# A vision tower with an LSTM and a routed FFN: scheduling the row transfers to the experts by halves of a token

## The chip, the cores and the metric

The kernel runs on one core of a Trainium2 chip. The metric is the device time of one execution in microseconds; for the kernel before, three runs gave 708.48, 709.62 and 711.95 us, median 709.62.

## What is computed

The reference, cut to what matters (x is 128 images of 3 x 224 x 224, HID = 128, 65 tokens an image, 16 experts):

```python
h = tokens(x)                                  # 64 patches by a 2352 x 128 projection, a class token, times pos_embed
h = h + lstm(layernorm(h))                     # 65 steps, one after the other, 4 gates of 128, batch 128
xt = layernorm(h).reshape(-1, 128)             # 65 * 128 = 8320 rows
probs = softmax(xt @ router_w.T + router_b)
topk_p, topk_i = lax.top_k(probs, 2)           # two experts for each row
out = sum over the two chosen experts e of  gate_e * (gelu(xt @ w1[e].T + b1[e]) @ w2[e].T + b2[e])
return h + out
```

## The kernel before

**Stages.** A token is one position for all 128 images, so each token is one row on each of the 128 partitions. One loop over slots (`slots`, L287) drives all engines: each engine runs `step(n)` for n = -5 and up, and from n = 61 on also `tile(n - 64)`, the expert tiles. Slots 0 to 64 are the 65 steps of the recurrence, and around each step the kernel does the patch projection of a token three slots ahead (TensorE L1114, with `xlo` on DVE, L752, and `xhi` on ACT, L515), layer norms, the routing of finished tokens and the loading of the expert weights, one piece a slot. From slot 64 (AHEAD) on come the 80 expert tiles of 256 rows, some 3 us each. At the end the results are read back and summed with the gates.

**The row transfers.** After the recurrence has given token t, ACT writes its normalized row to `pay[:, t % 24]` (L562). Tokens are routed in ten groups (`SIZES`, L50: six of 8, then 6, 4, 4, 3). When a group is routed, GpSimd (POOL) copies its two row numbers per token and partition to `slot_own` (L1058) and the tags to `pay` (L1062), and then sends each token twice, once for each of its two experts (choice 0 and choice 1), to the DRAM array `sent`: two indirect DMAs of 128 rows (L1070). Each token so has two halves. The expert tiles read `sent` with plain DMAs of SyncE (L460). POOL issues 65 x 2 = 130 such sends.

**The order on POOL.** All of this is one queue in program order. `step` of POOL (L1038) does in slot n: the lower half of the weight piece n - 1 (`ex_lo`, L1046, which waits for ACT's `ex_raw`, L576); `power(n)`, which is `rstd = veps ** -0.5` (L1082; it waits for DVE's `veps`, L710); where a group is ready, the two copies; and then the sends that the schedule puts on this slot. For n > 64, `power(n)` comes behind the sends. From tile 0 on, POOL also sends back each tile's results (L1092).

**Who waits for it.** `rstd` is waited for by DVE's `shift` (L722) and `xn` (L731), which stand ahead of the new hidden state (L736 to L742) and of `xlo` on DVE. `shift` is waited for by ACT's `pay` (L562). TensorE transposes `xn` (L1185) in the middle of the projection, so a late `rstd` holds it too. The buffers of `pay` are reused after 24 tokens: ACT (L561) and POOL (L1061) then wait for the sends of the token before, and SyncE waits for the last 24 tokens of the first six groups ahead of the first tile (L449) and for the last 24 of all ahead of tile 32 (L452).

**The schedule.** `send_slots` (L350) is worked out when the program is built. It goes through the tokens in order; a token may go no earlier than the slot after its group is ready (`routed(g) + 1`: slots 18, 26, 34, 42, 47, 55, 59, 63, 68 and 73); `room` says how many tokens a slot still takes. Before token 24 that is one a slot; then one and two in turn, and two from slot 64 on:

```python
if room == 0:
    n, room = n + 1, (2 if (n % 2 and n < AHEAD - 4) or n >= AHEAD else 1) if t >= STARTS[3] else 1
```

Worked out, the sends (halves) a slot are: 2 in slots 18 to 43; 4, 2, 4, 2, 4, 2, 4, 2, 4 in slots 44 to 52; none in 53 and 54; 2, 4, 2, 4, 2, 4, 2 in 55 to 61; 2 in 62, 63 and 64; 4, 4, 2 in 65 to 67; 2, 4, 2 in 68 to 70; 2, 4 in 73 and 74.

Of the kernel before, what the change touches and what calls it, by code (L numbers as in the profile page):

```python
# [33 lines left out]
E, FF = 16, 512  # L34
# [4 lines left out]
CAP = TOKENS + ROWS  # L39
# [15 lines left out]
AHEAD = 64  # L55
assert EARLY <= -(-(2 * P * sum(SIZES[:EARLY_GROUPS]) - E * (ROWS - 1)) // ROWS)
NX = 4
NPOS = 4
NP = 24
NO_ROW = float(1 << 20)  # L60
CT = 5

# [22 lines left out]
def tower(nc, x, w, w_rest, cls, pos, w_ih, w_hh, b_ih, b_hh, rw, rb, we, b1, b2, const, out):  # L85
# [3 lines left out]
    with ctx:  # L89
        def sb(name, shape, dt=F32):  # L90
            return ctx.enter_context(nc.sbuf_tensor(name, shape, dt))

        def sem(name):
            return ctx.enter_context(nc.semaphore(name))


        sent = nc.dram_tensor("sent", [E * CAP + ROWS, ROW], F32, kind="Internal").ap()
# [53 lines left out]
        ynT = sb("ynT", [HID, 2, B])  # L151
        pay = sb("pay", [P, NP, ROW])

# [15 lines left out]
        slot_own = sb("slot_own", [P, 4, 2, UG], I32)  # L169
# [85 lines left out]
        yn_done = sem("yn_done")  # L255
# [3 lines left out]
        ids_done = sem("ids_done")  # L259
        sent_done = [sem(f"sent_done{i}") for i in range(NP)]  # L260
        ex_in = [sem(f"ex_in{i}") for i in range(4)]
# [12 lines left out]
        tagged, dst_done = sem("tagged"), sem("dst_done")  # L274
# [11 lines left out]
        STARTS = np.cumsum([0] + SIZES).tolist()  # L286
        def slots(step, tile, steps_first=False):  # L287

            for n in range(-5, AHEAD + TILES_B + 4):
                if n <= AHEAD or steps_first:  # L290
                    step(n)
                if n >= AHEAD - 3:
                    tile(n - AHEAD)
                if n > AHEAD and not steps_first:
                    step(n)
# [8 lines left out]
        def place(t):  # L304

            g = max(i for i in range(GROUPS) if STARTS[i] <= t)
            return g, t - STARTS[g]
# [30 lines left out]
        def ready(g):  # L338

            return pieces_at(g) + slots_taken(g)  # L340

        def routed(g):

            return ready(g) + (1 if g < THIN else 0)
# [5 lines left out]
        def send_slots():  # L350

            slots, n, room = {}, 0, 0
            for t in range(T):
                first = routed(place(t)[0]) + 1
                if first > n:
                    n, room = first, 1
                if room == 0:
                    n, room = n + 1, (2 if (n % 2 and n < AHEAD - 4) or n >= AHEAD else 1) if t >= STARTS[3] else 1
                slots.setdefault(n, []).append(t)
                room -= 1  # L360
            return slots

        PLAN_A, PLAN_B = ready(EARLY_GROUPS - 1), ready(GROUPS - 1)
# [2 lines left out]
        def through(eng, s, t):  # L366
            eng.wait_ge(s, (t + 1))

        def norms(n):

            there = [k for k, t in ((0, n + 2), (1, n - 1)) if 0 <= t <= T - 1]
            return slice(there[0], there[-1] + 1) if there else None

        def normed(n):

            return (n + 3)
# [5 lines left out]
        def rows_sent(eng, t):  # L382
            eng.wait_ge(sent_done[t % NP], (t // NP + 1) * 32)

# [6 lines left out]
        def _(sp):  # L391
# [51 lines left out]
            def step_b(n):  # L443
                j = n + 3
                if 0 <= j <= TILES_B - 1:
                    if j == 0:
                        sp.wait_ge(tok_done, (T - 1 - 3))
                        sp.wait_ge(lo_done, (T - 1 - 3))
                        for t in range(STARTS[EARLY_GROUPS] - NP, STARTS[EARLY_GROUPS]):  # L449
                            rows_sent(sp, t)  # L450
                    if j == EARLY:
                        for t in range(T - NP, T):  # L452
                            rows_sent(sp, t)
# [43 lines left out]
        def _(act):  # L497
# [27 lines left out]
            def step(n):  # L525
# [31 lines left out]
                if t >= 0:  # L557

                    through(act, shift_done, t)
                    if t >= NP:  # L560
                        rows_sent(act, t - NP)  # L561
# [66 lines left out]
        def _(dve):  # L628
# [9 lines left out]
            dve.wait_ge(setup_dve, 1)  # L638
            dve.memset(pad[:, :, HID:HID + 1], NO_ROW)
            dve.wait_ge(setup_act, 2)  # L640
# [393 lines left out]
        @block.gpsimd  # L1034
        def _(pool):
            sends = send_slots()

            def step(n):  # L1038
                piece = n - 1
                if 0 <= piece <= PIECES - 1:  # L1040

                    through(pool, ex_hi_done, piece)
                    flat_hi = ex_hi[:, :, :, :].rearrange("p e m f -> p (e m f)")
                    flat_lo = ex_lo[:, :, :, :].rearrange("p e m f -> p (e m f)")
                    here = bass.ds(piece * PIECE, PIECE)
                    pool.tensor_tensor(flat_lo[:, here], ex_raw[:, piece % 4, :], flat_hi[:, here],  # L1046
                                       ALU.subtract).then_inc(ex_lo_done, 1)
                both = norms(n)
                if both and n <= AHEAD:
                    power(n, both)  # L1050
                for g in range(GROUPS):
                    if routed(g) + 1 == n:
                        pool.wait_ge(r_dve, (g + 1) * R)
                        if g >= 4:
                            for k in range(STARTS[g - 4], STARTS[g - 3]):
                                rows_sent(pool, k)
                        m, a = SIZES[g], STARTS[g] % NP
                        pool.tensor_copy(slot_own[:, g % 4, :, 0:m], slotf[:, :, 0:m]).then_inc(ids_done, 1)  # L1058
                        for k in range(STARTS[g], STARTS[g + 1]):
                            if k >= NP:  # L1060
                                rows_sent(pool, k - NP)  # L1061
                        pool.tensor_copy(pay[:, a:a + m, HID:ROW], tag[:, STARTS[g]:STARTS[g + 1], :]  # L1062
                                         ).then_inc(tagged, 1)
                for t in sends.get(n, ()):
                    g, col = place(t)
                    pool.wait_ge(ids_done, (g + 1))
                    through(pool, tagged, g)
                    through(pool, yn_done, t)
                    for k in range(2):
                        pool.indirect_dma_start(  # L1070
                            sent, bass.IndirectOffsetOnAxis(ap=slot_own[:, g % 4, k, col:col + 1], axis=0),
                            pay[:, t % NP, :], None, bounds_check=E * CAP - 1, oob_is_err=False
                        ).then_inc(sent_done[t % NP], 16)
                if both and n > AHEAD:
                    power(n, both)

            def power(n, both):

                pool.wait_ge(veps_done, normed(n))
                if n - 1 >= 1:  # L1080
                    through(pool, yn_done, n - 2)
                pool.tensor_tensor(rstd[:, both], veps[:, both],  # L1082
                                   cst[:, C_POW:C_POW + 1].to_broadcast([P, both.stop - both.start]),
                                   ALU.pow).then_inc(rstd_done, 1)

            def step_b(n):
                j = n - 3
                if 0 <= j <= TILES_B - 1:
                    through(pool, dst_done, j)
                    through(pool, y_done, j)  # L1090
                    for k in range(HALVES):
                        pool.indirect_dma_start(back, bass.IndirectOffsetOnAxis(ap=dsti[j % NO][:, k:k + 1], axis=0),  # L1092
                                                yo[j % NO][:, k, :], None, bounds_check=2 * TOKENS - 1,
                                                oob_is_err=False).then_inc(y_out[j % NO], 16)

            slots(step, step_b, steps_first=True)

        @block.tensor
# [236 lines left out]
```

## Time and profile before

| | us |
|---|---|
| three runs: lowest, median, highest | 708.48, 709.62, 711.95 |
| the profiled execution | 707.47 |
| its span, first to last instruction | 705.7 |
| busy in the span: PE (TensorE) / DVE / ACT / POOL | 624.5 / 574.8 / 489.5 / 416.9 |
| recurrence, first to last tanh of the cell | 28.4 to 405.5 |
| indirect sends to the experts, POOL, 130 | 151.7 |

Times in the rows below are in microseconds from the start of the span. In a timeline a row is: start, duration, engine, line of the kernel, operation, output <- input, shapes, count, and in brackets the idle time of the engine just ahead of it and what ended that. A send (`DMA_INDIRECT`) is busy on POOL while its descriptors are written, not while the data moves.

### The profile page before, as it was taken

How to read it: one execution, taken by the hardware profiler on the slowest of the kernel's cores; microseconds unless marked ns; L12 is line 12 of the kernel's file. 1: busy time of each engine (PE TensorE's matmuls, PEld its weight loads, DVE VectorE, ACT ScalarE, POOL GpSimd, SP SyncE). 2: the span in 40 equal slices, each digit the busy share in tenths (PEclk: the TensorE clock that was granted, in tenths of full speed). 3: DMA queues.
4: the chain of work that ended last, by engine and by line, in shares of the span. 5: the costliest groups of instructions: out<-in, count | busy, mean ns of one | idle time of the engine just before them, and what ended most of it. 6: DMA issues, size and time to landing. Idle time of an engine off the chain costs nothing.

```text
span 705.7 us, 25142 instructions
## 1 busy us (share of the span) xinstructions
PE 624.5 (89%) x7952; PEld 588.4 (83%) x7952; DVE 574.8 (81%) x1839; ACT 489.5 (69%) x1335; POOL 416.9 (59%) x446
## 2 busy tenths in 40 slices
PE   3999999999999999999989678998999999999400
PEld 3999999999999999999989567787788899988300
DVE  4687888888888888878998878887788888888487
ACT  4466666666666667666655577787788888888465
POOL 0122222587776776888477777777766666666500
PEclk9999999999999999999999989999999999999855
DMA  8887777788888888878773233455443333333198
GB/s 319 294 276 246 246 245 241 252 268 267 262 272 256 285 270 262 257 262 271 245 235 99 69 88 107 118 148 150 148 118 104 107 107 103 108 114 82 32 372 328
DMA packets 72189, 141.72 MB, mean 201 GB/s; under 512 B 13111, under 2 KB 55683, under 8 KB 63871
## 3 DMA queue, kind: packets, MB, share of 16 engines
q1 hardware_dynamic: 62416, 121.69, 54.2%
q0 software_dynamic: 9280, 17.21, 6.8%
q8 instruction: 70, 1.15, 0.6%
q10 hardware_dynamic: 366, 1.21, 0.5%
q14 instruction: 57, 0.46, 0.2%
HBM read 116.35 MB, written 25.66 MB: 201 GB/s over the span
## 4 chain that ended last, share of the span: by engine, by line
PE 28%; DVE 6%; DMA 5%; issue 5%; SPq 2%; ACT 2%; POOL 2%; POOLq 0%; ACTq 0%; DVEq 0%
PE bank L1269 12%; PE bank L1286 12%; DMA patches<-back 3%; PE bank L1243 2%; DMA patches<-sent 1%; POOL sent L1070 1%; DVE patches L963 1%; ACT patches L623 1%; DVE h L1031 0%; DVE patches L979 0%; ACT bank L587 0%; SPq L459 0%; ACT patches L596 0%; SPq L440 0%; SPq L441 0%
## 5 line engine op out<-in xcount | busy, mean ns | idle before, releaser
L1092 POOL DMA_INDIRECT back<-patches x160 | 156.4, 978 | 68.1 <-issue 56.5
L1114 PE MATMUL bank<-ws,patches 128*128 128x128 f32 (+1 forms) x1408 | 175.2, 281 | 11.9 <-DMA patches<-in_x 11.9
L1114 PEld LDWEIGHTS bank<-ws,patches 128*128 128x128 f32 (+1 forms) x1408 | 165.9, 195 | 12.1 <-issue 9.3
L1070 POOL DMA_INDIRECT sent<-pay,slot_own x130 | 151.7, 1167 | 39.2 <-issue 36.8
L587 ACT ACTIVATE bank<-bank,b1s 128x256 f32<-128x256 f32 x320 | 130.8, 454 | 43.7 <-PE bank L1269 43.4
L963 DVE TENSOR_TENSOR patches<-bank,patches 128x512 f16<-128x512 f32 x160 | 109.5, 685 | 30.6 <-ACT patches L596 23.5
L532 ACT ACTIVATE gate<-bank,lbias 128x128 f32<-128x128 f32 x260 | 74.1, 367 | 82.6 <-PE bank L1129 82.6
L1286 PE MATMUL bank<-ex_hi,patches 128*128 x1280 | 111.5, 219 | 5.2 <-DVE patches L979 4.5
L1269 PE MATMUL bank<-patches,ex_hi 128*128 128x256 f16 x640 | 111.6, 276 | 3.8 <-issue 2.0
L1082 POOL TENSOR_TENSOR rstd<-veps,cst 128x2 f32<-128x2 f32 (+1 forms) x68 | 57.0, 838 | 93.5 <-DVE veps L710 93.5
L596 ACT ACTIVATE patches<-bank 128x512 f16<-128x512 f32 x160 | 97.9, 613 | 0.0
L1286 PEld LDWEIGHTS bank<-ex_hi,patches 128*128 128x128 f16 x1280 | 86.4, 98 | 10.4 <-issue 7.9
L1114 PE MATMUL bank<-whi,xhi 128*128 128x128 f16 x512 | 89.1, 219 | 0.0
L1114 PE MATMUL bank<-wlo,xhi 128*128 128x128 f16 x512 | 89.0, 219 | 0.0
L1114 PE MATMUL bank<-whi,xlo 128*128 128x128 f16 x512 | 89.0, 219 | 0.0
L1269 PE MATMUL bank<-patches,ex_lo 128*128 128x256 f16 x320 | 88.1, 275 | 0.0
L1286 PE MATMUL bank<-ex_lo,patches 128*128 x640 | 88.0, 219 | 0.0
L515 ACT ACTIVATE xhi<-patches 128x512 f16<-128x512 f32 x128 | 80.7, 633 | 1.7 <-DMA patches<-in_x 1.7
L752 DVE TENSOR_TENSOR xlo<-patches,xhi 128x1024 f16<-128x1024 f32 x64 | 78.0, 1219 | 0.1
L1046 POOL TENSOR_TENSOR ex_lo<-ex_raw,ex_hi 128x256 f16<-128x256 f32 x64 | 48.7, 761 | 48.2 <-ACT ex_raw L576 47.4
L1269 PEld LDWEIGHTS bank<-patches,ex_hi 128*128 x640 | 56.0, 98 | 22.9 <-issue 12.6
L1114 PEld LDWEIGHTS bank<-whi,xhi 128*128 128x128 f16 x512 | 51.0, 100 | 0.0
(139 smaller groups left out, 1405.3 us busy)
## 6 DMA issues: line engine op xcount, KB each, us to landing
patches<-in_x SPq DMA_DIRECT2D x64, 1152.0 KB
patches<-sent SPq DMA_DIRECT2D x80, 130.0 KB
patches<-back SPq DMA_DIRECT2D x13, 640.0 KB, 6.5
ex_raw<-in_we SPq DMA_DIRECT2D x64, 128.0 KB
patches<-in_b SPq DMA_DIRECT2D x80, 64.0 KB
posr<-in_pos SPq DMA_DIRECT2D x65, 64.0 KB
out_tower<-h SPq DMA_DIRECT2D x13, 320.0 KB, 5.4
back<-patches POOLq DMA_INDIRECT x160
```

Of the source, the lines that this page charges most:

```text
L515: return act.activation(xhi[r][:, a:b, :], xraw[q][:, a:b, :], ACT.Copy)
L532: last = act.activation(gate[:, GATE_AT[g], :], ps_gate[n % 2][:, g * B:(g + 1) * B], ACT.Tanh, bias=lbias[:, 2, g:g + 1], scale=(1.0 if g ...
L587: last = act.activation(up[:, cols], up[:, cols], ACT.Gelu, bias=b1s[:, bass.ds(e * FC + 2 * half + i, 1)], scale=1.0 / E_SCALE)
L596: act.activation(hhi[n % 4][:, half * 512:(half + 1) * 512], ps_up(n, half)[:, :], ACT.Copy).then_inc(hhi_done, 1)
L752: dve.tensor_tensor(xlo[r][:, :, :], xraw[q][:, 0:KS, :], xhi[r][:, :, :], ALU.subtract).then_inc(lo_done, 1)
L963: dve.tensor_tensor(hlo[n % 4][:, cols], ps_up(n, half)[:, :], hhi[n % 4][:, cols], ALU.subtract).then_inc(hlo_done, 1)
L1070: pool.indirect_dma_start(sent, bass.IndirectOffsetOnAxis(ap=slot_own[:, g % 4, k, col:col + 1], axis=0), pay[:, t % NP, :], None, bounds_ ...
L1082: pool.tensor_tensor(rstd[:, both], veps[:, both], cst[:, C_POW:C_POW + 1].to_broadcast([P, both.stop - both.start]), ALU.pow).then_inc(rs ...
L1092: pool.indirect_dma_start(back, bass.IndirectOffsetOnAxis(ap=dsti[j % NO][:, k:k + 1], axis=0), yo[j % NO][:, k, :], None, bounds_check=2 ...
L1114: last = pe.matmul(bank_of, l, w_, start=(c == KS and k == 0), stop=(c == KS - 1 and k == 2))
L1269: last = pe.matmul(ps_up(n, half)[:, i * ROWS:(i + 1) * ROWS], w1, r, start=(k == 0), stop=(k == 2))
L1286: last = pe.matmul(ps_down(j)[:, a * HID:(a + 1) * HID], h, w2, start=(c == 0 and k == 0 and a == 0), stop=(c == FC - 1 and k == 2), skip_ ...
```

## The change

Only the schedule of the sends and the loop that issues them change. The schedule now goes by halves of a token: `room` counts sends. A slot in which a group becomes ready takes 3; the next ones take 2 up to slot 39, 3 up to slot 63 and 4 from there on. The two halves of a token may so fall into two slots; the waits for the row numbers, the tags and the row stand ahead of the first half only.

```diff
+SENDS = 3
+SENDS_FEW = 40
...
             for t in range(T):
-                first = routed(place(t)[0]) + 1
-                if first > n:
-                    n, room = first, 1
-                if room == 0:
-                    n, room = n + 1, (2 if (n % 2 and n < AHEAD - 4) or n >= AHEAD else 1) if t >= STARTS[3] else 1
-                slots.setdefault(n, []).append(t)
-                room -= 1
+                for choice in range(2):
+                    first = routed(place(t)[0]) + 1
+                    if first > n:
+                        n, room = first, SENDS
+                    if room == 0:
+                        n, room = n + 1, 2 if n < SENDS_FEW else SENDS if n < AHEAD else 4
+                    slots.setdefault(n, []).append((t, choice))
+                    room -= 1
...
-                for t in sends.get(n, ()):
+                for t, choice in sends.get(n, ()):
                     g, col = place(t)
-                    pool.wait_ge(ids_done, (g + 1))
-                    through(pool, tagged, g)
-                    through(pool, yn_done, t)
-                    for k in range(2):
-                        pool.indirect_dma_start(
-                            sent, bass.IndirectOffsetOnAxis(ap=slot_own[:, g % 4, k, col:col + 1], axis=0),
-                            pay[:, t % NP, :], None, bounds_check=E * CAP - 1, oob_is_err=False
-                        ).then_inc(sent_done[t % NP], 16)
+                    if choice == 0:
+                        pool.wait_ge(ids_done, (g + 1))
+                        through(pool, tagged, g)
+                        through(pool, yn_done, t)
+                    pool.indirect_dma_start(
+                        sent, bass.IndirectOffsetOnAxis(ap=slot_own[:, g % 4, choice, col:col + 1], axis=0),
+                        pay[:, t % NP, :], None, bounds_check=E * CAP - 1, oob_is_err=False
+                    ).then_inc(sent_done[t % NP], 16)
```

Worked out, the sends a slot become: 3 in slots 18, 26 and 34, 2 in 19 to 24, 27 to 32 and 35 to 40, 1 in 25, 33 and 41; 3 in 42 to 51, 2 in 52, none in 53 and 54; 3 in 55 to 64; 4, 2, 0 in 65 to 67; 3, 4, 1 in 68 to 70; 3, 3 in 73 and 74.

## Rows read from the trace of the kernel before

**Rows 1.** The page: busy time of the engines, and the group of the sends.
```profile
PE 624.5 (89%) x7952; PEld 588.4 (83%) x7952; DVE 574.8 (81%) x1839; ACT 489.5 (69%) x1335; POOL 416.9 (59%) x446
...
L1070 POOL DMA_INDIRECT sent<-pay,slot_own x130 | 151.7, 1167 | 39.2 <-issue 36.8
```
**Rows 2.** Windows, slots 42 to 53 and 55 to 61: length, busy PE, PEld, DVE, ACT, POOL; clock.
```profile
269.50:342.64 73.14, 70.28 (x917) 68.93 (x916) 62.51 (x222) 48.29 (x146) 56.80 (x61) 1.00 0.82 262
349.43:395.97 46.54, 42.50 (x540) 40.75 (x538) 40.97 (x162) 26.52 (x81) 34.02 (x38) 1.00 0.50 160
```
**Rows 3.** Timeline of POOL, slot 28 to 29.
```profile
188.70 0.88 POOL L1082 TENSOR_TENSOR rstd<-veps,cst 128x2 f32<-128x2 f32 x1 [0.70 <-DVE veps L710]
...
191.12 1.88 POOL L1070 DMA_INDIRECT sent<-pay,slot_own  x1 [0.30 <-issue]
...
194.42 0.88 POOL L1082 TENSOR_TENSOR rstd<-veps,cst 128x2 f32<-128x2 f32 x1 [0.71 <-DVE veps L710]
```
**Rows 4.** Timeline of DVE, slot 28.
```profile
190.94 1.22 DVE L752 TENSOR_TENSOR xlo<-patches,xhi 128x1024 f16<-128x1024 f32 x1
```
**Rows 5.** Timeline of POOL, slots 44 to 46.
```profile
280.98 0.88 POOL L1082 TENSOR_TENSOR rstd<-veps,cst 128x2 f32<-128x2 f32 x1 [1.45 <-DVE veps L710]
...
286.98 0.92 POOL L1046 TENSOR_TENSOR ex_lo<-ex_raw,ex_hi 128x256 f16<-128x256 f32 x1
287.87 0.77 POOL L1082 TENSOR_TENSOR rstd<-veps,cst 128x2 f32<-128x2 f32 x1
...
290.18 1.89 POOL L1070 DMA_INDIRECT sent<-pay,slot_own  x1 [0.30 <-issue]
292.07 0.70 POOL L1046 TENSOR_TENSOR ex_lo<-ex_raw,ex_hi 128x256 f16<-128x256 f32 x1
293.20 0.88 POOL L1082 TENSOR_TENSOR rstd<-veps,cst 128x2 f32<-128x2 f32 x1 [0.43 <-DVE veps L710]
```
**Rows 6.** Timeline of DVE, slot 45 (L717 is the cell update).
```profile
287.41 0.64 DVE L717 SCALAR_TENSOR_TENSOR gate<-cab 128x128 f32<-128x128 f32 x1
...
289.99 1.22 DVE L752 TENSOR_TENSOR xlo<-patches,xhi 128x1024 f16<-128x1024 f32 x1
```
**Rows 7.** Timeline of POOL, slot 26, which begins a group.
```profile
177.26 0.88 POOL L1082 TENSOR_TENSOR rstd<-veps,cst 128x2 f32<-128x2 f32 x1 [1.33 <-DVE veps L710]
...
180.81 0.97 POOL L1070 DMA_INDIRECT sent<-pay,slot_own  x1 [0.30 <-issue]
```
**Rows 8.** Timeline of POOL, the three `rstd` of slots 18 to 20.
```profile
130.79 0.85 POOL L1082 TENSOR_TENSOR rstd<-veps,cst 128x2 f32<-128x2 f32 x1 [1.51 <-DVE veps L710]
...
137.43 0.77 POOL L1082 TENSOR_TENSOR rstd<-veps,cst 128x2 f32<-128x2 f32 x1
...
142.58 0.89 POOL L1082 TENSOR_TENSOR rstd<-veps,cst 128x2 f32<-128x2 f32 x1 [0.44 <-DVE veps L710]
```
**Rows 9.** Timeline of POOL, slot 49.
```profile
313.12 0.74 POOL L1082 TENSOR_TENSOR rstd<-veps,cst 128x2 f32<-128x2 f32 x1
...
317.11 0.69 POOL L1046 TENSOR_TENSOR ex_lo<-ex_raw,ex_hi 128x256 f16<-128x256 f32 x1
```
**Rows 10.** Slots 55 to 61: two DVE lines (ns min/median/max), and DVE's wait in slot 59.
```profile
L717 DVE SCALAR_TENSOR_TENSOR gate<-cab x7: 291/293/647, 349.7 to 389.6; 128x128 f32<-128x128 f32 x7
...
L710 DVE TENSOR_SCALAR veps<-mv x8: 168/170/449, 349.2 to 395.7; 128x2 f32<-128x2 f32 x8
...
377.30 0.16 DVE L722 SCALAR_TENSOR_TENSOR shift<-mv,rstd 128x1 f32<-128x1 f32 x1 [0.61 <-POOL rstd L1082]
```
**Rows 11.** Timeline of POOL, the `rstd` of slots 63 and 64.
```profile
400.42 0.82 POOL L1082 TENSOR_TENSOR rstd<-veps,cst 128x1 f32<-128x1 f32 x1 [0.15 <-DVE veps L710]
...
404.83 0.80 POOL L1082 TENSOR_TENSOR rstd<-veps,cst 128x1 f32<-128x1 f32 x1
```
**Rows 12.** Timelines of DVE and ACT, the end of slot 64.
```profile
406.70 0.15 DVE L722 SCALAR_TENSOR_TENSOR shift<-mv,rstd 128x1 f32<-128x1 f32 x1
...
406.88 0.49 ACT L562 ACTIVATE pay<-h,shift,rstd 128x128 f32<-128x128 f32 x1 [1.03 <-DVE shift L722]
```

## The prediction

> **What bounds the kernel now.** I read the page first for the shares: TensorE is busy for 89% of the span, GpSimd (POOL) for 59%, and 130 indirect sends take 151.7 us of that [rows 1]. A share over the span hides that POOL is not evenly loaded, so next comes the windows view, cut at the `rstd` instructions of chosen slots [rows 2]. Slots 42 to 53 last 73.14 us, 12 steps, with TensorE's clock at 1.00 of its full 2.4 GHz. A step that nothing disturbs lasts 5.72 us, read from one `rstd` to the next in slot 28 [rows 3], so these twelve cost 73.14 - 12 x 5.72 = 4.50 us more than undisturbed ones. That is what an even schedule could win at best here. Slots 55 to 61 take 46.54 us, 6.5 over their 7 x 5.72, but DVE is busy 40.97 us of them with routing and planning, so only part of it is POOL's.
>
> Then the POOL timeline shows the mechanism. In slot 28 (two sends) `rstd` starts 0.70 us after POOL was free, when `veps` is there: POOL is on time [rows 3]. Slot 44 has four sends; its `ex_lo` starts only at 286.98, behind them, and the next `rstd` at 287.87, 6.89 us after the last one; slot 45 has two, and after 5.33 us POOL waits for `veps` again [rows 5]. The pair takes 12.22 us against 11.44: +0.78. Two things pass this on: `shift` and `xn` on DVE wait for `rstd`, and an `ex_lo` that has slipped onto DVE's `veps` and cell update lengthens them (the cell update from a median of 0.293 to 0.647 us, `veps` from 0.170 to 0.449) [rows 6, 10].
>
> A third fact decides the case. In slot 28 DVE's `xlo` starts at 190.94 and runs 1.22 us; the send that starts behind it, at 191.12, takes 1.88 us, not 0.97, and ends 0.87 us after `xlo` does [rows 3, 4, 7]. In slot 45 the same: `xlo` at 289.99, send at 290.18, 1.89 us [rows 5, 6]. A send that starts just behind `xlo` is held by it.
>
> **The change part by part.** The sends stay 130; a send more costs its 0.97 us and a gap of 0.30 [rows 5, 7]: 1.27 us. Working the two loops: slots 19 to 24, 27 to 32 and 35 to 40 keep two sends each, shifted by half a token, slots 25, 33 and 41 have one; all these are on time as slot 28 is, so I cost them at nothing (cover: the 0.70 us that POOL waits for `veps`). What changes is the first slot of each group, slots 42 to 52, slots 55 to 61, and slots 62 to 67.
>
> Slots 18, 26 and 34, three sends for two. In slot 26 the second send ends 180.81 + 0.97 - 177.26 = 4.52 us after `rstd` [rows 7]; a third ends at 5.79, and `rstd` follows 0.89 us behind the start of `ex_lo` [rows 5]: 6.70 us instead of 5.72, late by 0.98. What lateness costs is seen in slot 18, which is late already: 130.79 to 137.43 to 142.58 is 6.64 + 5.15, 0.35 over two steps [rows 8]. So slots 26 and 34 cost 6.70 + 5.15 - 11.44 = 0.41 each, and slot 18, beyond its slack, the whole 1.27. Sum +2.1. Ends: nothing, if the slack is larger than slot 18 shows, and 3 x 1.27 = 3.8, if there is none.
>
> Slots 42 to 53, three a step. Slot 42 begins a group (tag copies) and costs 6.70 as above, and leaves POOL late. From there I take slot 45, the row nearest: after a late `rstd` its `ex_lo` came 292.07 - 287.87 = 4.20 us later, with the second send held [rows 5]; one send more gives 5.47, and with 0.89 the next `rstd` is at 6.36 us. That is over 5.72, so POOL stays late, `xlo` again starts before the second send, and the state repeats itself. Slots 43, 44, 45, 50 and 51 (three routing operations on DVE, as slot 45) take 6.36; slots 48 and 49 (none) 6.15, from slot 49's 317.11 - 313.12 = 3.99 plus 1.27 and 0.89 [rows 9]. In slot 46 four routing operations put `xlo` behind the start of the second send, so it is not held and POOL catches up: 5.72. Slot 47 begins a group: 6.70. Slot 52 has two sends: 5.33 as slot 45 [rows 5], and 53 none: 5.72. Sum: 2 x 6.70 + 5 x 6.36 + 2 x 6.15 + 2 x 5.72 + 5.33 = 74.27 against 73.14 [rows 2]: +1.1. Ends: -4.5 (all twelve undisturbed), and +2.2 (slots 46, 48 and 49 at 6.36 too, 75.3).
>
> A rule of the Trainium skill speaks against this hold. SBUF — State Buffer, section "Who interferes with whom", has it that a `tensor_tensor` with both inputs in SBUF "takes only the pair's read interface, and descriptor generation needs the write interface: inferred", so `xlo`, a TENSOR_TENSOR, would not hold a send. The rows show it held, 1.88 and 1.89 us. By the rule the sum would lose its holds; I go by the rows, and the case is a rival below.
>
> Slots 55 to 61, three for two and four in turn. DVE is the bound there. Of the seven steps three carry an `ex_lo` pushed onto DVE by four sends; each costs up to 0.28 + 0.35 = 0.63 [rows 10], two of the three somewhat less: 1.7, and DVE waits 0.61 for a late `rstd` in slot 59 [rows 10]. With three sends, even held, `ex_lo` is through at 6.36 after `rstd`, as worked out above, and a step there is 46.54 / 7 = 6.65, so it clears `veps` in five of the steps; the two that begin a group (55, 59) get a collision of 0.35 each. Net -1.7 - 0.6 + 0.7 = -1.6. Ends: -2.3, and +0.7.
>
> Slots 62 to 64. Two sends become three, where the projections are over and a step is 4.4 us (400.42 to 404.83 [rows 11]). POOL has no room: the third sends of slots 62 and 63 put the `rstd` of slot 64 at 404.83 + 2 x 1.27 less the 0.15 us that POOL waited, 407.22, and its end, 0.80 on, at 408.0 [rows 11]. Behind it stands DVE's `shift` at 406.70, behind that ACT's `pay` at 406.88, then ACT's table load and the GELU of the first tile, and on DVE the rounding of tile 1's input [rows 12]: all expert tiles start 408.0 - 406.7 = 1.3 later. Ends: 0, if the first tiles take it up, and 2.5.
>
> The rest at nothing. Slots 65 to 67 go from 4, 4, 2 to 4, 2, 0 sends and the later groups from 2, 4, 2 and 2, 4 to 3, 4, 1 and 3, 3: in the tile stretch POOL only sends results back, and DVE waits for these 12 tiles later at the soonest; if that cover is gone, a tile waits one send, 1.27. The row buffers are waited for by ACT 24 tokens later (7 slots or more) and SP's first tile load looks for token 47, whose last half moves one place forward. The extra check of the choice adds no instruction; the waits for the second half fall away.
>
> **Sum:** +2.1 + 1.1 - 1.6 + 1.3 = +2.9 us on the profiled execution, 707.47 us (span 705.7). The median of the three runs shown is 2.15 above that execution, and I put the change on it: 709.62 + 2.9 = 712.5. A measurement of this kernel can tell about 0.5% from no change, here 3.5 us; +2.9 is inside.
>
> **The rivals.** (1) The third sends are not held: then POOL's cycle is 6.36 - 0.86 = 5.50, below the 5.72 of a step, it recovers behind each group start, and slots 42 to 53 take 2 x 6.70 + 2 x 5.50 + 8 x 5.72 = 70.16: -3.0 in place of +1.1, sum -1.2, 708.4. For it: slot 46's order shows that sends get ahead of `xlo` when DVE has more to do. Against: slots 45 and 49, both held. This is also what the skill's rule above would give. Chance 0.25. (2) Lateness under one microsecond costs nothing, since `rstd` is wanted only when routing on DVE is done: slots 42 to 53 fall to 12 x 5.72, -4.5, slots 26 and 34 to zero, the end of the recurrence to zero: 1.3 - 4.5 - 1.6 = -4.8, 704.8. Against it stands slot 45's 0.78 and slot 18's 0.35. Chance 0.10. (3) On the other side, clearly slower: the late state does not end in slots 46 and 52 but runs into the planning slots, and `ex_lo` meets `veps` and the cell update in each of slots 55 to 61, 7 x 0.63 = 4.4 against 1.7 now. It decides once `ex_lo` starts within half a microsecond of `veps`. Then 2.1 + 1.1 + 0.64 (slot 46 at 6.36) + 2.7 + 1.3 = +7.8, 717.4. Against: DVE has 6 us and more per step there. Chance 0.15.
>
> **How the numbers follow.** Forecast 0.50, rivals 0.25, 0.10, 0.15. The range leaves out rival 2's point and rival 3's upper half and takes in the forecast with its bounds and rival 1 down to 2 us below: 706.5 to 716.0. Faster by over 3.5 us is rival 2 and a sliver of rival 1: 0.12. Slower by over 3.5 us is rival 3 and some 0.4 of the forecast, 0.20: together 0.35. Between: 0.53.
>
> **What would show it.** In the profile after: the second send of slots 43, 44, 45, 48 and 49 at some 1.7 to 1.9 us, and `rstd` to `rstd` there at 6.2 to 6.4; slot 26 at 6.7; a cell update of 0.64 us in more than the early slots but in at most two of slots 55 to 61; DVE's last `shift` of the recurrence waiting for `rstd`. If sends of 0.97 to 1.03 fill slots 43 to 51 and the steps are 5.72, rival 1 or 2 holds and I am wrong by 3 to 8 us; if the steps of 55 to 61 grow past 46.5 us in sum, rival 3.

## The result, and the profile after

The changed kernel took 711.78 us, the median of 30 runs (708.62 to 715.82), against 708.50 for the kernel before over its 30 runs in the same sessions: ratio 1.0049, 95% interval 1.0036 to 1.0062. It is slower by 3.3 to 3.5 us, where 712.5 and +2.9 were forecast. One of the 30 runs before took 2244.39 us; the medians hardly feel it, and the ratio leaves it out. The profiled execution took 714.23 us (span 712.4), 6.8 us more than the one of before; half of that gap lies in tiles 16 to 32 (56.33 us for 52.87, the last line of each of the two fences of windows below), a stretch that varies as much without the change (experiments 5 and 6).

The page of the changed kernel (line numbers behind the schedule are 3 higher): the same 130 sends, slightly longer on average (1186 ns for 1167 in [rows 1]).

```profile
L1073 POOL DMA_INDIRECT sent<-pay,slot_own x130 | 154.2, 1186 | 39.9 <-issue 37.3
```

The windows view of the changed kernel, cut at the same events as before: slots 18 to 41; of those 26 and 27; slots 42 to 53; slots 55 to 61; the `rstd` of slot 62 to tile 0's result (DVE's first instruction on it, line 982, line 979 in the kernel before); tiles 16 to 32, from result to result. Columns: stretch, length, busy time of PE, PEld (TensorE's weight loads), DVE, ACT, POOL, TensorE's granted clock as a share of 2.4 GHz, DMA share, GB/s.

```profile
130.55:271.10 140.55, 139.00 (x1829) 137.82 (x1828) 119.47 (x436) 95.04 (x290) 103.49 (x102) 1.00 0.80 264
178.02:189.89 11.87, 11.66 (x152) 11.42 (x151) 10.33 (x37) 7.93 (x26) 9.43 (x11) 1.00 0.85 256
271.10:345.32 74.22, 70.79 (x917) 68.98 (x916) 65.05 (x222) 48.10 (x146) 59.61 (x60) 1.00 0.79 259
352.12:397.70 45.58, 42.14 (x540) 40.67 (x538) 40.62 (x162) 26.53 (x81) 34.52 (x39) 1.00 0.50 165
397.70:422.56 24.86, 16.54 (x131) 12.80 (x131) 18.65 (x66) 16.36 (x46) 19.83 (x23) 0.79 0.25 71
...
476.29:532.62 56.33, 49.55 (x610) 42.63 (x609) 40.20 (x97) 40.71 (x97) 36.75 (x39) 1.00 0.45 132
```

And the kernel before, for the stretches that [rows 2] does not hold:

```profile
130.79:269.50 138.71, 138.57 (x1829) 137.76 (x1828) 118.80 (x436) 94.76 (x290) 103.23 (x103) 1.00 0.83 268
177.26:188.70 11.44, 11.44 (x152) 11.39 (x151) 9.79 (x37) 7.86 (x26) 8.56 (x11) 1.00 0.85 264
395.97:419.00 23.03, 15.74 (x131) 11.73 (x131) 17.60 (x66) 16.26 (x46) 18.31 (x22) 0.85 0.25 70
...
472.45:525.32 52.87, 49.29 (x613) 42.83 (x611) 40.15 (x98) 40.66 (x97) 38.25 (x40) 1.00 0.49 140
```

| stretch | forecast | measured, after less before |
|---|---|---|
| slots 18 to 41 (three group starts) | +2.1 | 140.55 - 138.71 = +1.84 |
| slots 42 to 53 (three a step) | +1.1 | 74.22 - 73.14 = +1.08 |
| slots 55 to 61 | -1.6 | 45.58 - 46.54 = -0.96 |
| end of the recurrence, to tile 0's result | +1.3 | 24.86 - 23.03 = +1.83 |
| sum | +2.9 | +3.79 |

The held cycle is there. POOL in slots 43 and 44 of the changed kernel, and DVE beside it (line 720 is the cell update):

```profile
277.90 0.77 POOL L1085 TENSOR_TENSOR rstd<-veps,cst 128x2 f32<-128x2 f32 x1
...
280.21 1.88 POOL L1073 DMA_INDIRECT sent<-pay,slot_own  x1 [0.30 <-issue]
282.39 0.97 POOL L1073 DMA_INDIRECT sent<-pay,slot_own  x1 [0.30 <-issue]
283.37 0.91 POOL L1049 TENSOR_TENSOR ex_lo<-ex_raw,ex_hi 128x256 f16<-128x256 f32 x1
284.25 0.77 POOL L1085 TENSOR_TENSOR rstd<-veps,cst 128x2 f32<-128x2 f32 x1
...
286.55 1.90 POOL L1073 DMA_INDIRECT sent<-pay,slot_own  x1 [0.30 <-issue]
```
```profile
283.79 0.65 DVE L720 SCALAR_TENSOR_TENSOR gate<-cab 128x128 f32<-128x128 f32 x1
...
286.37 1.22 DVE L755 TENSOR_TENSOR xlo<-patches,xhi 128x1024 f16<-128x1024 f32 x1
```

No `rstd` waits for `veps` (no brackets); the second send starts 0.18 us behind `xlo` at 286.37, takes 1.90 us, and ends 0.86 us behind `xlo`'s end. `rstd` to `rstd` is 284.25 - 277.90 = 6.35 us, against the 6.36 worked out from slot 45 of [rows 5].

### The profile page after: what moved, and what is told of

It reads as the page before. It is cut to its first block, busy times and chain, and to the rows that moved or that the text cites. A ratio compares the mean times of both kernels' runs of the same rounds, so it can differ in the third digit from the quotient of the medians.

```text
span 712.4 us, 25142 instructions
## 1 busy us (share of the span) xinstructions
PE 626.0 (88%) x7952; PEld 589.1 (83%) x7952; DVE 578.9 (81%) x1839; ACT 490.1 (69%) x1335; POOL 419.8 (59%) x446
## 4 chain that ended last, share of the span: by engine, by line
PE 31%; DVE 8%; issue 8%; DMA 6%; SPq 4%; POOL 3%; ACT 2%; POOLq 0%; ACTq 0%; DVEq 0%
PE bank L1272 11%; PE bank L1289 11%; PE bank L1117 4%; DMA patches<-back 3%; POOL sent L1073 2%; PE bank L1246 2%; DMA patches<-sent 2%; PE bank L1127 1%; SPq L462 1%; SPq L463 1%; DVE patches L966 1%; ACT patches L626 1%; SPq L471 1%; SPq L472 1%; SPq L443 1%
## 5 line engine op out<-in xcount | busy, mean ns | idle before, releaser
L1073 POOL DMA_INDIRECT sent<-pay,slot_own x130 | 154.2, 1186 | 39.9 <-issue 37.3
```

The costliest lines, as they stand in the source:

```text
L1073: pool.indirect_dma_start(sent, bass.IndirectOffsetOnAxis(ap=slot_own[:, g % 4, choice, col:col + 1], axis=0), pay[:, t % NP, :], None, bo ...
```

## The experiments

All stretches below are cut at the same events. From slot 18 to slot 61 each comes out the same to 0.1 us whenever the sends and the order on DVE in it are the same, so one profile weighs them. The end of the recurrence is less steady (24.86 and 25.29 us with the same sends in slots 62 to 66, experiment 1), and the totals carry an interval of some 0.1% to either side, 0.7 to 1.0 us.

**1. The first slots of the groups.** Slots 18 to 41 get two each again.

```diff
-                        n, room = first, SENDS
+                        n, room = first, SENDS if first > SENDS_FEW else 2
```

> The changed schedule, but slots 18 to 41 send two a slot as before the change. Theory: the third sends of slots 18, 26 and 34 cost 12.79, 11.87 and 11.85 us for two steps against 11.79 and 11.44, some 1.8 us in all, and nothing gives it back. Expected: from the rstd of slot 18 to that of slot 42 138.7 us as before the change, not 140.5, the rest as in the changed kernel, in all 1.8 us less than the changed kernel (ratio to before 1.002 to 1.003). Rival, that a later stretch takes such delays up: the total of the changed kernel.

710.31 us, ratio 1.0031 (1.0020 to 1.0043). The windows view of this run, slots 18 to 41 and the end of the recurrence:

```profile
131.51:270.22 138.71, 138.56 (x1829) 137.77 (x1828) 118.83 (x436) 94.76 (x290) 103.18 (x102) 1.00 0.82 267
...
396.77:422.06 25.29, 16.35 (x131) 12.19 (x131) 18.84 (x66) 16.58 (x46) 19.96 (x23) 0.80 0.24 70
```

138.71 to the hundredth: the 1.84 us come from the three third sends alone. The total fell by 1.5 us (711.78 to 710.31) of the 1.8; the end of the recurrence was 0.4 longer here.

**2. The end of the recurrence.** Slots 62 to 64 get two each.

```diff
-                        n, room = first, SENDS
+                        n, room = first, 2 if first == AHEAD - 1 else SENDS
...
-                        n, room = n + 1, 2 if n < SENDS_FEW else SENDS if n < AHEAD else 4
+                        n, room = n + 1, 2 if n < SENDS_FEW or 61 <= n < AHEAD else SENDS if n < AHEAD else 4
```

> The changed schedule, but slots 62 to 64 send two each as before the change (then 4, 4, 1). Theory: the third sends at the end of the recurrence delay the first tile by 1.8 us, by ex_lo falling on the cell update of DVE in steps 63 and 64. Expected: from the rstd of slot 62 to that of slot 64 8.9 us, not 11.2, cell updates of 0.3 us there, first tile's result 23.0 us after the rstd of slot 62, not 24.9, in all 1.8 us less than the changed kernel. Rival, that the lower clock of TensorE in that stretch makes the delay and not the sends: 24.9 stays.

711.46 us, ratio 1.0041 (1.0028 to 1.0055). The windows view, `rstd` of slot 62 to the first tile's result, and below it DVE's two instructions of the cell in steps 63 and 64, of this run and then of the changed kernel:

```profile
398.63:421.88 23.25, 15.83 (x131) 12.13 (x131) 17.53 (x66) 16.32 (x46) 18.03 (x22) 0.85 0.27 68
```
```profile
403.25 0.43 DVE L717 SCALAR_TENSOR_TENSOR cab<-gate 128x256 f32<-128x256 f32 x1
403.71 0.29 DVE L720 SCALAR_TENSOR_TENSOR gate<-cab 128x128 f32<-128x128 f32 x1
...
407.54 0.53 DVE L717 SCALAR_TENSOR_TENSOR cab<-gate 128x256 f32<-128x256 f32 x1 [0.34 <-ACT gate L535]
408.11 0.29 DVE L720 SCALAR_TENSOR_TENSOR gate<-cab 128x128 f32<-128x128 f32 x1
```
```profile
402.90 0.66 DVE L717 SCALAR_TENSOR_TENSOR cab<-gate 128x256 f32<-128x256 f32 x1
...
407.45 0.95 DVE L717 SCALAR_TENSOR_TENSOR cab<-gate 128x256 f32<-128x256 f32 x1 [0.35 <-ACT gate L535]
408.44 0.64 DVE L720 SCALAR_TENSOR_TENSOR gate<-cab 128x128 f32<-128x128 f32 x1
...
410.26 0.15 DVE L725 SCALAR_TENSOR_TENSOR shift<-mv,rstd 128x1 f32<-128x1 f32 x1
```

1.6 of the 1.83 us are gone without the third sends, but only 1.0 of them is shown to be theirs. That 1.0 us lies at the cell's two instructions, 0.23 + 0.42 + 0.35 longer while POOL's pushed-back `ex_lo` runs beside them (it starts at 402.57 in step 63 and at 408.07 in step 64); `shift`, where I had put the cost, waits for nothing (410.26, no bracket).

The other 0.58 us of the 1.61 stands ahead of the cell. ACT's gates of step 63 (the activations of the cell's four gates) start 401.73 - 397.70 = 4.03 us behind the `rstd` of slot 62 in the changed kernel, 402.08 - 398.63 = 3.45 us in this run, and 399.20 - 395.97 = 3.23 us in the kernel before. The windows of the five us behind that `rstd`, and ACT's gates, of the kernel before and then of the changed kernel:

```profile
396.00:401.00 5.00, 2.54 (x33) 2.28 (x33) 4.20 (x18) 2.98 (x10) 4.35 (x5) 1.00 0.25 75
...
399.20 1.14 ACT L532 ACTIVATE gate<-bank,lbias 128x128 f32<-128x128 f32 x4
```
```profile
398.00:403.00 5.00, 3.31 (x28) 3.25 (x29) 3.44 (x17) 2.96 (x10) 4.19 (x5) 0.66 0.24 78
...
401.73 1.14 ACT L535 ACTIVATE gate<-bank,lbias 128x128 f32<-128x128 f32 x4 [0.63 <-PE bank L1132]
```

TensorE idles 2.3 us for `xn` in both kernels. In the two us that follow it was granted 0.50 of full clock in the changed kernel, that is 1.2 GHz (0.53 in its second profile, experiments 5 and 6), 0.67 in this run and 1.00 in the kernel before, and the gates waited for it (0.63 in the bracket). The third sends alone do not bring this on: experiment 1 has them too, was granted 1.00 there and has its gates at 3.23 us. It lost more all the same (25.29), with 0.36 + 0.38 + 0.47 us at the cell and the new hidden state. Why the clock fell earlier in the changed kernel stays open. In the total only 0.3 us appear (711.46 for 711.78); with some 0.9 us to either side of each, that can be told neither from 1.0 nor from nothing.

**3. Three a slot only in slots 55 to 61.**

```diff
-                        n, room = first, SENDS
+                        n, room = first, SENDS if 53 < first < AHEAD - 1 or first > AHEAD else 2
...
-                        n, room = n + 1, 2 if n < SENDS_FEW else SENDS if n < AHEAD else 4
+                        n, room = n + 1, (4 if n % 2 else 2) if SENDS_FEW < n < 53 else 2 if n < 53 or 61 <= n < AHEAD else SENDS if n < AHEAD else 4
```

> Three a slot only in slots 55 to 61; slots 18 to 54 and 62 to 64 as before the change. Theory: only there the even schedule pays, since ex_lo is through before DVE's veps: slots 55 to 61 at 45.6 us, not 46.5, the other stretches as before the change, in all 1.0 us under the kernel before (ratio 0.9985), faster than both. Rival, that the gain is given back in slots 62 to 64: the time of the kernel before.

708.75 us, ratio 1.0004 (0.9994 to 1.0015). The windows view, slots 55 to 61 and tiles 0 to 16:

```profile
348.88:394.46 45.58, 42.13 (x540) 40.66 (x538) 40.65 (x162) 26.51 (x81) 34.61 (x40) 1.00 0.51 165
...
417.47:471.30 53.83, 48.98 (x615) 42.27 (x616) 46.77 (x139) 39.95 (x95) 40.23 (x46) 1.00 0.44 121
```

The 0.96 us are won where they were expected, but the total misses the expected 0.9985, and its interval leaves that out. The rival has the right total for a wrong reason: slot 62 to tile 0's result took 23.01 us, as in the kernel before. The tiles took some of the gain, 53.83 us for 53.45; where the rest went is not shown.

**4. xlo behind the second send.** The direct test of the hold: DVE is given two or three instructions whose results nobody reads (some 0.2 us each) ahead of `xlo`; the sends are those of the changed kernel.

```diff
+                if 43 <= n <= 51:
+                    for i in range(2 if n not in (48, 49) else 3):
+                        dve.bn_stats(spare[:, 3 * (n - 43) + i, :], pad[:, 0, 0:HID])
                 if 1 <= t <= T - 1:
...
                     dve.tensor_tensor(xlo[r][:, :, :], xraw[q][:, 0:KS, :], xhi[r][:, :, :],
```

> The changed schedule, with two small DVE instructions (three in slots 48 and 49) whose results nobody reads ahead of xlo in slots 43 to 51, so that xlo starts behind the second send of a late step. Theory, that the hold of a send by xlo keeps POOL late: second sends of some 1.0 us, steps of 5.5 to 5.9 us in slots 43 to 45 and 48 to 51, slots 42 to 53 in some 71.4 us, not 74.2, in all 2.8 us less than the changed kernel although DVE has more to do. Rival, that POOL's work for three sends is too long in itself: 74.2 us or more, and no less in all.

710.05 us, ratio 1.0022 (1.0011 to 1.0032). The windows view of slots 42 to 53, POOL in slot 43, and DVE's `xlo`:

```profile
272.83:344.05 71.22, 70.25 (x917) 69.08 (x916) 64.70 (x242) 48.23 (x146) 54.92 (x60) 1.00 0.85 269
```
```profile
279.62 0.77 POOL L1089 TENSOR_TENSOR rstd<-veps,cst 128x2 f32<-128x2 f32 x1
...
281.93 0.97 POOL L1077 DMA_INDIRECT sent<-pay,slot_own  x1 [0.30 <-issue]
283.20 1.00 POOL L1077 DMA_INDIRECT sent<-pay,slot_own  x1 [0.30 <-issue]
...
285.02 0.83 POOL L1089 TENSOR_TENSOR rstd<-veps,cst 128x2 f32<-128x2 f32 x1
```
```profile
282.15 1.21 DVE L759 TENSOR_TENSOR xlo<-patches,xhi 128x1024 f16<-128x1024 f32 x1
```

Now `xlo` starts 0.22 us behind the second send, which takes 0.97, and the next `rstd` comes 5.40 us on, not 6.35. The stretch falls by 3.0 us, with the same sends, and with more work on DVE (x242 for x222). The hold is the cause; the number of sends alone is not. The total fell by 1.7 us only (711.78 to 710.05), where 2.8 was expected.

The other rows of the eleven profiles agree. In slots 18 to 61 every send that started 0.17 to 1.12 us behind the start of `xlo` ended 0.83 to 0.88 us behind its end, so the hold is the shorter the later the send starts; sends that started ahead of `xlo` and ran into it took 0.97 to 1.26 us.

**5 and 6. Both kernels once more.**

> The kernel before, profiled once more. Theory: the stretches of the recurrence come out the same to 0.1 us (slots 18 to 41 138.7, 42 to 53 73.1, 55 to 61 46.5, rstd of slot 62 to the first tile's result 23.0), and the stretch of tiles 16 to 32, where SyncE's queue sets the pace, varies by a microsecond or more from the 52.9 of the first profile. Rival, that the sends set that stretch: 52.9 again.

> The changed kernel, profiled once more. Theory: 140.5, 74.2, 45.6 and 24.9 us in the four stretches as in its first profile, and tiles 16 to 32 off from the 56.3 of the first profile by a microsecond or more. Rival, that the change itself makes that stretch 3.5 us longer: 56.3 again.

710.07 and 712.88 us, one run each. The windows view of the kernel before, second profile, and of the changed kernel, second profile (slots 42 to 53, tiles 16 to 32):

```profile
269.40:342.56 73.16, 70.30 (x917) 68.94 (x916) 62.57 (x222) 48.27 (x146) 56.76 (x61) 1.00 0.84 263
...
472.48:528.75 56.27, 50.78 (x613) 44.34 (x614) 40.19 (x97) 40.72 (x97) 38.23 (x40) 0.97 0.45 132
```
```profile
271.96:346.19 74.23, 70.78 (x917) 68.97 (x916) 65.08 (x222) 48.12 (x146) 59.54 (x60) 1.00 0.81 259
...
477.03:531.10 54.07, 49.28 (x610) 42.64 (x609) 40.19 (x98) 40.70 (x97) 36.88 (x39) 1.00 0.48 136
```

The four stretches of the recurrence repeat to 0.05 us. Tiles 16 to 32 take 52.87 or 56.27 in the same kernel before, 56.33 or 54.07 in the changed one, with TensorE waiting 1.2, 4.0, 4.5 and 2.8 us in it for the tile loads from `sent`; tiles 32 to 48 take 47.31 to 47.56 in all eleven profiles. So the 3.5 us between the two first profiles are no more than the unchanged kernel varies by, and the table above, not the two spans, says what the change did.

**7. The parts together.** Experiment 4's instructions, two a slot in slots 18 to 41 and 62 to 64, three in 42 to 51 and 55 to 61.

```diff
-                        n, room = first, SENDS
+                        n, room = first, SENDS if SENDS_FEW < first < AHEAD - 1 or first > AHEAD else 2
...
-                        n, room = n + 1, 2 if n < SENDS_FEW else SENDS if n < AHEAD else 4
+                        n, room = n + 1, 2 if n < SENDS_FEW or n == 52 or 61 <= n < AHEAD else SENDS if n < AHEAD else 4
```

> Two a slot in slots 18 to 41 and 62 to 64 as before the change, three in 42 to 51 and 55 to 61, with the idle DVE instructions ahead of xlo in slots 43 to 51. Theory: the parts add up. Slots 42 to 53 in 71.2 us (1.9 under the kernel before), slots 55 to 61 in 45.6 (1.0 under), the rest of the recurrence as before the change, in all 2.9 us under the kernel before (ratio 0.996). Rival, that the tile stretch behind takes the gain back: ratio 0.999 or more with the same two stretches.

707.39 us, ratio 0.9975 (0.9965 to 0.9985): a little faster than both kernels. The windows view, slots 42 to 53 and 55 to 61, and tiles 0 to 16:

```profile
270.63:341.81 71.18, 70.20 (x917) 69.08 (x916) 64.66 (x242) 48.16 (x146) 54.89 (x61) 1.00 0.88 269
348.62:394.17 45.55, 42.13 (x540) 40.65 (x538) 40.63 (x162) 26.51 (x81) 34.53 (x39) 1.00 0.52 166
...
417.19:471.43 54.24, 49.22 (x617) 42.54 (x618) 46.98 (x138) 39.89 (x95) 40.63 (x46) 1.00 0.43 121
```

Both stretches are as expected, 3.0 us in all, but the total (1.2 us in the medians, 1.8 by the ratio) lies between the theory and the rival; tiles 0 to 16 give 0.8 back (53.45 before).

**8. A reorder in place of idle instructions.** The schedule of experiment 7, and in slots 43 to 51 `routing(n)` stands on DVE behind `h2_lo`.

```diff
-                    routing(n)
+                    if not 43 <= n <= 51:
+                        routing(n)
...
                     dve.tensor_tensor(h2_lo[:, n % 2, :], h2[:, n % 2, :], h2_hi[:, n % 2, :],
                                       ALU.subtract).then_inc(h_lo_done, 1)
+                    if 43 <= n <= 51:
+                        routing(n)
```

> The schedule of the run before this one, without the idle DVE instructions; in slots 43 to 51 DVE's routing pieces stand behind the new hidden state instead of ahead of it, so that in a late step they come between and xlo starts later. Theory: second sends not held in slots 43 to 45, 50 and 51, still held in 48 and 49, which have no routing pieces: slots 42 to 53 in some 72 us, 1.1 under the kernel before, in all 2.1 us under it (ratio 0.997). Rival, that the hold comes from something else than xlo's start: 74.2 us there.

707.52 us, ratio 0.9984 (0.9972 to 0.9996). The windows view of slots 42 to 53, POOL's second sends of slots 43 (routing pieces) and 48 (none), and DVE's `xlo` in both:

```profile
270.35:342.33 71.98, 70.42 (x917) 69.06 (x916) 62.63 (x222) 47.62 (x146) 56.12 (x60) 1.00 0.85 266
```
```profile
279.45 0.97 POOL L1076 DMA_INDIRECT sent<-pay,slot_own  x1 [0.30 <-issue]
...
309.30 1.71 POOL L1076 DMA_INDIRECT sent<-pay,slot_own  x1 [0.30 <-issue]
```
```profile
280.02 1.22 DVE L758 TENSOR_TENSOR xlo<-patches,xhi 128x1024 f16<-128x1024 f32 x1
...
308.95 1.22 DVE L758 TENSOR_TENSOR xlo<-patches,xhi 128x1024 f16<-128x1024 f32 x1
```

In one and the same kernel the send ahead of `xlo` takes 0.97 us and the one behind it 1.71. With a plain reorder the stretch is 1.2 us shorter than before the change and 2.2 shorter than in the changed kernel; the two steps without routing pieces stay held. Of the 2.1 us expected in all, 1.0 to 1.1 appear.

**9. The tiles' sends as before the change.** Experiment 7, with all slots from 61 on as in the kernel before.

```diff
-                        n, room = first, SENDS if SENDS_FEW < first < AHEAD - 1 or first > AHEAD else 2
+                        n, room = first, SENDS if SENDS_FEW < first < AHEAD - 1 else 2
...
-                        n, room = n + 1, 2 if n < SENDS_FEW or n == 52 or 61 <= n < AHEAD else SENDS if n < AHEAD else 4
+                        n, room = n + 1, 2 if n < SENDS_FEW or n == 51 or 60 <= n < AHEAD or n == 69 else SENDS if n < AHEAD else 4
```

> Three a slot in slots 42 to 51 and 55 to 60 alone, with the idle DVE instructions ahead of xlo in slots 43 to 51; slots 18 to 41 and all slots from 61 on as before the change (2 in 61 to 64, then 4, 4, 2, 2, 4, 2, 2, 4). Theory: 71.2 us in slots 42 to 53, 45.6 to 45.9 in slots 55 to 61, and the 0.4 to 0.8 us that tiles 0 to 16 took longer wherever the sends behind slot 64 were others are back at 53.5: in all 2.6 to 2.9 us under the kernel before (ratio 0.996). Rival, that those tiles go slower because they start earlier and not by the sends: 53.9 to 54.2 and a ratio of 0.9975.

705.83 us, ratio 0.9962 (0.9948 to 0.9976), the best of all. Slots 42 to 53 took 71.14 us and slots 55 to 61 45.53. The windows view, tiles 0 to 16:

```profile
416.79:470.85 54.06, 48.98 (x618) 42.60 (x619) 46.67 (x139) 39.93 (x95) 40.45 (x46) 1.00 0.44 121
```

The total is that of the theory, the tiles are those of the rival: 54.06, with the very sends of the kernel before. So the sends behind slot 64 are not what makes tiles 0 to 16 some 0.6 us longer; what does stays open. In the four profiles in which tile 0's result comes before 418 us these tiles take 53.83 to 54.24 us, in the seven later ones 53.45 to 53.85, which fits the rival and does not prove it. The intervals of experiments 7 and 9 overlap, so that 9 beats 7 is not shown.

## Why the prediction was right

**The sum.** +2.9 was forecast, +3.3 measured in the medians (30 runs each), +3.79 by the four stretches. The direction, the four places and their signs came out. Two sizes were off, both towards too low a cost (0.64 us in slots 55 to 61, 0.5 at the end of the recurrence); the group starts were over-sized by 0.3. That 712.5 is so near 711.78 is in part luck: the median it starts from, 709.62, was 1.1 us above that of the 30 runs, and the change was put 0.4 too low. Two small slips moved nothing: the held send of slot 28 ends 0.84 us behind `xlo`, not 0.87 [rows 3, 4], and 5.79 + 0.89 is 6.68, not 6.70 (6.69 to 6.71 measured in slots 26 and 34).

**The group starts** (+2.1; +1.84). Slots 26 and 27 take 11.87 us, 11.85 were worked out from [rows 5, 7, 8]. Slot 18 was over-sized: its two steps went from 11.79 to 143.34 - 130.55 = 12.79, 1.00 and not 1.27, so some slack was left. Experiment 1 shows that nothing else is in it.

**Slots 42 to 53** (+1.1; +1.08). The held cycle was 6.34 to 6.37 us where 6.36 was forecast, and experiments 4 and 8 show its cause. That the sum is so exact is again in part luck: slot 46 took 5.95 us for 5.72 and slot 42 6.80 for 6.70, against 6.23 for 6.70 in slot 47. Rival 1, no hold, falls. With it falls, for this case, the inference of the Trainium skill (SBUF — State Buffer, "Who interferes with whom") that a `tensor_tensor` leaves the shared write interface to descriptor generation: the sends that started 0.17 us and more behind `xlo`, a TENSOR_TENSOR, were held in every kernel here. The 70.16 us that I gave rival 1 are 1.1 under what lifting the hold of the second send brings, 71.2. Rival 2, that lateness costs nothing, falls with the same rows, and rival 3 with slots 55 to 61, which got shorter.

**Slots 55 to 61** (-1.6; -0.96). Here a term is missing. What I had priced came out almost to the size. The lengthening of `veps` and cell updates fell from 1.69 us to 0.42: no cell update is long any more (next fence, first line), where I had left two, and of `veps` only that of slot 55 is, 0.586 us. DVE's wait in slot 59 fell from 0.61 to 0.29 us. Together that is -1.59. What I had put at nothing is the rest of DVE's work: the planning instructions that now stand beside POOL's sends grew by some 0.8 us; one that takes 0.16 us in the kernel before (second line) takes 0.67 beside a held send (third line). All 162 DVE instructions of the stretch together are only 0.52 us shorter, which with the 0.32 of the wait makes 0.84 of the measured 0.96.

```profile
L720 DVE SCALAR_TENSOR_TENSOR gate<-cab x7: 291/293/294, 352.4 to 391.7; 128x128 f32<-128x128 f32 x7
...
387.28 0.16 DVE L944 TENSOR_SCALAR tabi<-tabj 1x32 int32<-1x32 f32 x1
...
389.17 0.67 DVE L947 TENSOR_SCALAR tabi<-tabj 1x32 int32<-1x32 f32 x1
```

**The end of the recurrence** (+1.3; +1.83). The time of `rstd` came out, the path behind it did not. The `rstd` of slot 64 came 11.19 us behind that of slot 62 (11.25 were forecast) and ended at 409.51. The step that failed is "behind it stands DVE's `shift`": `shift` started only at 410.26 and did not wait for it, because the recurrence itself had become later still. By experiment 2 that has two parts: 0.80 us against the kernel before at the gates of step 63 (4.03 for 3.23), with TensorE at 0.50 of its clock, and 1.0 us at the cell's instructions of steps 63 and 64, beside which `ex_lo` ran, pushed back by the third send. The second is the collision that I had priced for the slots before and forgot here; the first was in no term of the sum, and by experiment 1 it does not come with the sends. So +1.3 near +1.83 is luck in its mechanism. By these rows a late `rstd` alone would have cost some 1.1 us, an estimate: it ended 11.81 us behind the `rstd` of slot 62, and `shift` started at 10.73 in the kernel before.

**The rest at nothing.** Tiles 0 to 16 took 53.73 us in the changed kernel for 53.45; the second profiles have 53.58 and 53.50, so no difference is shown there.

## What to carry to other kernels

Evening out a queue's work helps only if the evened amount fits into every step with what holds it; a cycle of three sends took 5.40 us without a hold (experiment 4, slot 43), less than a step of 5.72, and 6.35 with a hold of 0.9 us, so a step that was late every other time became late every time. Work out the cycle after a late start, not the one after a punctual start: here the late start itself brought on the hold. And where two instructions on different engines get in each other's way, the order of their starts is a lever: having `xlo` start 0.22 us behind the second send and not 0.18 ahead of it (slot 43 of experiment 4 and slot 44 of the changed kernel) was worth 3.0 us in slots 42 to 53, where the schedule cost 1.1. And price what a moved instruction will run beside in its new place, as well as what it no longer runs beside: the two stretches that were mis-sized both lacked that.

## What was not expected of the hardware

A TENSOR_TENSOR on DVE with both inputs in SBUF held POOL's indirect send when it started 0.18 us ahead of it (1.90 us) and not when it started 0.22 us behind it (0.97 us); a held send ended 0.83 to 0.88 us behind its end, whether it had started 0.17 or 1.12 us behind its start. In the other direction, POOL's `ex_lo` lengthened DVE's cell update from 0.29 to 0.65 us in slot 44. TensorE's granted clock fell to 0.50 ahead of step 63's gates in the changed kernel and not in experiment 1, which has the same sends there, and moved those gates by 0.80 us. Tiles 16 to 32, for most of which SyncE issues three DMAs a step, took 52.87 and 56.27 us in two executions of the same kernel, which is as much as the whole effect of the change.
